# Second attention: the order of the key tiles in a group's second half of queries

## The diff under test

The second half of the causal attention takes its key tiles in the order 0, 4, 1, 5, 2, 6, 3, 7 in place of 0 to 7. The pieces of next group's maxima keep their own order and are spread over the tiles by columns, as they were. In the second half the tile with 256 queries no longer holds a `weigh` back; in the first half it does, as before. The first attention keeps its order (`range(ST)` before; CT is 4 and ST is 8).

```diff
         def key_tiles(c):
-            return range((c + 1) * CT if causal else ST)
+            if causal and c:
+                return [kt for pair in zip(range(CT), range(CT, ST)) for kt in pair]
+            return range(CT if causal else ST)
 
         def first_q(kt, c):
             return max(kt * P - c * CH, 0) if causal else 0
@@ causal_tile @@
                     products = (heads, maxima)[n]
                     had[n] += products[1]
                     make_next(products)
-                if first_q(kt, c) == CH // 2:
+                if c == 0 and first_q(kt, c) == CH // 2:
                     return before + [(g, c, kt)]
                 for step in before:
                     weigh(*step)
```

## The program it belongs to

```python
def _attention(x, Wq, Wk, Wv, Wo):          # 16 heads of 16 channels, s = 1024
    b, s, d = x.shape
    q = (x @ Wq.T).reshape(b, s, H, HD)
    k = (x @ Wk.T).reshape(b, s, H, HD)
    v = (x @ Wv.T).reshape(b, s, H, HD)
    scores = jnp.einsum('bqhd,bkhd->bhqk', q, k) / np.sqrt(HD).astype(np.float32)
    causal = jnp.tril(jnp.ones((s, s), bool))
    scores = jnp.where(causal, scores, jnp.finfo(scores.dtype).min)
    probs = jax.nn.softmax(scores, axis=-1)
    out = jnp.einsum('bhqk,bkhd->bqhd', probs, v).reshape(b, s, d)
    return out @ Wo.T

x = x + _layernorm(_L0_attn_ref(_layernorm(x), ...))
x = x + _layernorm(_L0_ffn_ref(_layernorm(x), ...))      # holds _attention
```

## Baseline

| | |
|---|---|
| median of three runs | 1893.12 us (1888.4 to 1899.69) |
| the profiled execution's own time | 1898.82 us, span 1897.0 us |
| mean granted clock of TensorE | 0.969 |
| PE busy over the span | 1813.6 us (96%) |
| DVE busy | 1331.6 us (70%) |
| ACT busy | 1154.8 us (61%) |
| one exponential of L814, mean of both attentions | 0.590 us |

### Profiler output for the unedited kernel

How to read it: one execution, slowest core, us unless ns; L and a number is a source line. 1 busy time by engine, 2 the same in 40 slices (tenths; PEclk the granted TensorE clock), 3 DMA queues, 4 the chain that set the end, 5 groups by cost and what they waited for, 6 DMA issues and landing times.

```text
span 1897.0 us, 35986 instructions
## 1 busy us (share of the span) xinstructions
PE 1813.6 (96%) x13888; PEld 1019.8 (54%) x13904; DVE 1331.6 (70%) x1914; ACT 1154.8 (61%) x2188; POOL 383.2 (20%) x435
## 2 busy tenths in 40 slices
PE   6998999999999999998998899999999999999997
PEld 5883333333333333333665555555555547888886
DVE  6878889999889998873765677777777723433333
ACT  3330888888888888886332367676766753333332
POOL 5332101000000000001110123232310102344433
PEclk9995999999999999999999699999999979999999
DMA  6594344445334333401689648585655401221110
GB/s 237 204 272 89 63 61 61 60 61 85 52 52 55 52 52 52 63 9 40 232 248 330 93 82 117 89 122 76 85 78 77 67 10 48 68 66 44 44 45 23
DMA packets 176589, 173.71 MB, mean 92 GB/s; under 512 B 80076, under 2 KB 132828, under 8 KB 174396
## 3 DMA queue, kind: packets, MB, share of 16 engines
q1 hardware_dynamic: 172860, 164.09, 43.9%
q0 software_dynamic: 1648, 5.13, 0.8%
q10 hardware_dynamic: 1936, 2.50, 0.4%
HBM read 98.85 MB, written 71.30 MB: 90 GB/s over the span
## 4 chain that ended last, share of the span: by engine, by line
PE 63%; DVE 27%; issue 4%; ACT 3%; DMA 2%; POOL 1%; SPq 1%; POOLq 0%; ACTq 0%; DVEq 0%
DVE rmax L871 22%; PE a_o_ps L991 13%; PE a_s L964 12%; PE a_ring L940 8%; PE g_gate_ps L1959 5%; PE g_down_ps L1998 5%; PE g_up_ps L1959 5%; PE r_pair_ps L536 4%; PE a_ring L978 2%; PE a_s L910 2%; ACT a_p L814 2%; PE r_v_ps L523 1%; PE f_row_ps L1514 1%; PE a_ring L910 1%; DMA k_scr<-f_parts 1%
## 5 line engine op out<-in xcount | busy, mean ns | idle before, releaser
L814 ACT ACTIVATE a_p<-a_s 128x512 f32<-128x512 f32 (+1 forms) x1632 | 878.1, 590 | 293.4 <-PE a_s L964 249.3
L871 DVE TENSOR_REDUCE rmax<-a_ring 128x1 f32<-128x1024 f32 (+3 forms) x944 | 891.0, 966 | 165.7 <-PE a_ring L940 132.3
L991 PE MATMUL a_o_ps<-a_p,v 128*32 128x256 f32 (+3 forms) x5624 | 489.1, 424 | 5.6 <-ACT a_p L814 1.8
L964 PE MATMUL a_s<-q,k 64*128 64x512 f32 (+3 forms) x1132 | 350.7, 400 | 6.6 <-DMA q<-maxparts 2.9
L940 PE MATMUL a_ring<-k,q 62*128 62x512 f32 (+3 forms) x896 | 343.1, 462 | 11.4 <-DVE rmax L871 9.4
L940 PE MATMUL a_ring<-a_k,a_q 62*128 62x512 f32 (+3 forms) x896 | 317.9, 429 | 2.3
L964 PE MATMUL a_s<-a_q,a_k 64*128 64x512 f32 (+3 forms) x1044 | 315.1, 393 | 3.6 <-ACT a_p L814 3.0
L964 PEld LDWEIGHTS a_s<-q,k 64*128 64x128 f32 x1132 | 169.2, 189 | 149.4 <-ACT a_p L814 129.2
L991 PEld LDWEIGHTS a_o_ps<-a_p,v 128*32 128x32 f32 x5624 | 114.4, 108 | 231.1 <-ACT a_p L814 170.9
L964 PEld LDWEIGHTS a_s<-a_q,a_k 64*128 64x128 f32 x1044 | 154.2, 188 | 144.0 <-ACT a_p L814 120.3
L940 PEld LDWEIGHTS a_ring<-k,q 62*128 62x128 f32 x896 | 154.5, 203 | 44.0 <-DVE rmax L871 36.7
(11 more groups left out here) (203 smaller groups left out, 2396.3 us busy)
## 6 DMA issues: line engine op xcount, KB each, us to landing
v<-v_scr SPq DMA_DIRECT2D x64, 256.0 KB, 12.5
q<-q_scr SPq DMA_DIRECT2D x108, 128.0 KB, 7.2
k<-k_scr SPq DMA_DIRECT2D x54, 256.0 KB, 9.1
a_q<-q_scr SPq DMA_DIRECT2D x96, 128.0 KB, 7.3
a_k<-k_scr SPq DMA_DIRECT2D x48, 256.0 KB, 9.3
v_scr<-r_v SPq DMA_DIRECT2D x8, 1024.0 KB, 4.4
q_scr<-r_parts SPq DMA_DIRECT2D x16, 512.0 KB, 4.1
k_scr<-r_parts SPq DMA_DIRECT2D x16, 512.0 KB, 3.1
```

Of the source, the lines that this page charges most:

```text
L814: nc.scalar.activation(probs[j % 2][:, h:h + heads, lo:hi], s_ps[n % SB][:, 0:heads * (hi - lo)].rearrange("p (n w) -> p n w", n=heads), A ...
L871: nc.vector.tensor_reduce(out, scores, AX.X, ALU.max).then_inc(ring_free, 1)
L964: last = nc.tensor.matmul(ps, k[rows, h + i, kt * P:(kt + 1) * P], q[rows, c, h + i, lo:hi], start=not diagonal, stop=not diagonal or i == ...
L991: last = nc.tensor.matmul(o_ps[h * VW:(h + 1) * VW, lo:hi], va[g % VSETS][:, kt, h, :], probs[j % 2][:, h, lo:hi], start=kt == 0 and lo == ...
```

## Expected

No engine saturated, PE and ACT waiting in turn; DVE at 84% was the nearer bound, a second half going from 20.66 to 19.8 us. 0.8 us in each of 16 groups gave 1893 - 13 = 1880 us, 8 in 10 between 1862 and 1898.

## On the chip

Change in run time: +0.53%.

| | before | changed |
|---|---|---|
| median | 1893.12 us (1888.4 to 1899.69) | 1905.21 us (1903.89 to 1915.75) |
| ratio, with 95% interval | | 1.0053 [1.0028, 1.0079] |
| the profiled execution's own time | 1898.82 us | 1903.92 us |
| mean granted clock, mean of the timed runs | 0.9695 (58 runs) | 0.9649 (7 runs) |

The medians of the table lie 12.1 us apart and the ratio says 10 us, 0.53%; what follows goes by the ratio.

What follows compares the result with a forecast made beforehand.

Steps and rivals of the forecast that it cites:

- Mixing the tiles: Second half of the causal attention: alternating whole and diagonal tiles saves about 13 us over 16 groups.
- idle engines taken for a backlog: Second half: ACT and DVE work off a whole tile's backlog during the next masked tile, 20.66 to 19.8 us, 0.8 less.
- The price of the products issued apart: Second half: the joined products (1.28 us) are issued apart again, perhaps 0.1 us more.
- My way to the other side: Tiles 7 and 6 behind whole tiles: PE waits 0.6 us at two places per group, 19 us, 1912 us; slower over 0.5%: 0.14.
- the last group might gain less: Last of the 16 groups: it has no maxima and may gain less than 0.8 us; no size given.

## Looking back

### Why the prediction was wrong

The prediction was 1880 us, faster; measured were 1905.21 us, 0.53% slower. The main cause of the slower time is TensorE's granted clock in the last of the 16 groups: with the changed order there the kernel ran at a lower mean clock, 0.9647 in place of 0.9695, which answers to 7.6 us; when that group's clock was brought to 1.00, the order cost 1.8 us in the whole kernel. Mixing the tiles, from which I forecast 13 us, moved each other group by 0.1 us, the wrong way.

**The step that failed first: idle engines taken for a backlog.** I read that ScalarE was busy 82% in the second half's whole key tiles (those below the diagonal) and 57% in its diagonal tiles, and concluded that the diagonal tiles could work off what the whole ones had piled up, 0.8 us a group by VectorE's busy share. The mixed order filled no idle time: in a second half ScalarE stood idle 6.47 us in both orders (21.05 less 14.58 and 21.15 less 14.68), VectorE 4.40 and 4.46 us. A check was at hand in the windows that I had added up: PE counted as busy in 20.29 us of their 20.66, so that by this count, which hides short waits, only 0.37 us were left to save. (Nor did I take off the 0.1 us that I had named as a cost; 16 times 0.7 us are 11, not 13.) The timelines show no backlog at ScalarE. In the kernel before, ScalarE runs dry at the start of a whole tile and of the diagonal tile behind it alike, and waits for the tile's first scores while PE has just been at the products of the tile before:

```profile
1274.20 2.07 ACT L814 ACTIVATE a_p<-a_s 128x512 f32<-128x512 f32 x4 [0.58 <-PE a_s L964]
...
1277.32 2.13 ACT L814 ACTIVATE a_p<-a_s 128x512 f32<-128x512 f32 x5 [1.05 <-PE a_s L964]
```

In the changed kernel it does so at tile 5 and again at each of the tiles behind it (2, 6, 3 and 7):

```profile
1275.70 1.57 ACT L817 ACTIVATE a_p<-a_s 128x512 f32<-128x512 f32 x3 [0.98 <-PE a_s L967]
...
1277.64 2.07 ACT L817 ACTIVATE a_p<-a_s 128x512 f32<-128x512 f32 x4 [0.37 <-PE a_s L967]
...
1280.68 1.08 ACT L817 ACTIVATE a_p<-a_s 128x512 f32<-128x512 f32 x2 [0.97 <-PE a_s L967]
...
1282.55 2.06 ACT L817 ACTIVATE a_p<-a_s 128x512 f32<-128x512 f32 x4 [0.79 <-PE a_s L967]
...
1285.29 0.60 ACT L817 ACTIVATE a_p<-a_s 128x512 f32<-128x512 f32 x1 [0.68 <-PE a_s L967]
```

Each tile is a round of its own: scores, exponentials meanwhile, then the products with v of the tile before, which leave ScalarE without scores. Only the second tile of the half has no such wait, in either order; there two copies fill ScalarE. The idle time is in the rounds, and their order did not fill it. Measured, the second half took 21.05 us in the old order, 21.15 in the mixed one, and 20.92 with tiles 0, 4, 1, 5, 2, 3 mixed but the short tiles 6 and 7 together at the end; with one more bank for scores and one fewer for the maxima it was 22.65 in the old and 22.93 in the mixed order. (In the last two the ring of maxima was itself short, and a bank for scores beside the full ring was not tried.) What bounds a round from within, the score banks, the ring of maxima or the latencies between the engines, stays open.

**The price of the products issued apart was right in kind and too small.** I put 0.1 us on it; the two blocks take 0.85 + 0.64 us in place of 1.28, 0.2 us more, and the short tiles behind whole ones together with this cost 0.23 us a half, which the gain of 0.13 us from mixing does not pay. My way to the other side, waits of 1.2 us a group at tiles 6 and 7 and a time of 1912 us, came near the time by the wrong road: those places cost 0.23 us, not 1.2.

**The step that was missing: the clock in the last group.** I wrote that the last group might gain less, and looked no further. There PE has no maxima to form, and the granted clock falls from 1.00 (2.4 GHz) to 0.50 (1.2 GHz) in both kernels' traces while they are still in that group's first half of queries, whose order is the same. In the two traces it came back at 1555 us in the old order and at 1564 us in the new. That the time hangs on this clock is shown by three measurements:

- With the changed order in the last group alone the kernel took 1906.47 us, ratio 1.0046 [1.0022, 1.0071], nearly the whole loss from one group of sixteen. With it everywhere but there the ratio was 1.0022 [1.0002, 1.0042]. The intervals overlap, so the split is rough.
- The mean granted clock over the runs is 0.9695 before, 0.9649 with the change and 0.9647 with the order changed in the last group alone. Since 0.01 of clock goes with 15.8 us among the runs of the kernel before, 0.0046 answers to 7.3 us of the 10; the 0.1 us of each steady group makes another 1.5. The runs with the order changed in the last group alone lie only 0.7 us above the line that the kernel before gives for their clock.
- When the last group formed unused maxima like the others, its clock stayed at 1.00, it took 36.79 us in the old order and 36.71 in the changed one, and the kernels took 1891.82 and 1893.57 us. The order's cost shrank from 10 us to 1.8, and both medians lay below those with the group left thin (the ratio of the old order, 0.998 [0.996, 1.0001], just touches 1).

Single traces do not settle this difference between the orders. Of the kernels with unchanged banks and no work added, four traces with the last group in the old order had it at 41.16, 42.88, 42.96 and 44.90 us, at granted clocks of 0.83, 0.76, 0.76 and 0.73; in the changed order two traces had 43.05 us at 0.80 and 46.34 us at 0.71. In either order the group is longer where its clock is lower. That the changed order meets the lower clock more often rests on the mean clocks of the runs, which also hold a second stretch of varying clock, where the second attention begins (0.60 and 0.69 in two traces of the kernel before).

The Trainium skill, "TensorE: Matmul & The Clock Gate", Part 1, says that "the default state is throttled, and activity releases the throttle". The last group agrees with this in direction: 221 matmuls went with 0.76 of the clock, 309 with 1.00. Why the mixed order keeps the lower level longer is open. A guess, which no run tested: before the clock came back, the old order had PE on whole tiles one after another, and the mixed one puts tiles of masks and short matmuls between them. Against it stands the trace with the order changed in the last group alone, where the clock was low for 17 us only. Nor is it known why the clock was also slightly lower (0.9679) with the changed order everywhere but in the last group.

### What to carry to other kernels

Different busy shares of an engine in two kinds of tiles are no backlog to be smoothed. Look in the timeline whether the engine still has work queued when the next tile begins; where it starts each tile with a wait for that tile's first input, as here, expect little from the order of tiles (0.13 us of 21 at best here). And add up the busy time of the fullest engine in the same windows: a forecast that goes below it, while no work is removed, needs a reason.

Look at the thin last round of a pipeline by itself, with its granted clock: here one group of sixteen made nearly the whole difference. And where such a stretch runs at the lower clock, judge it by the clocks of many runs; a single trace of each kernel showed 5 of the 10 us, and one of an experiment showed none.

### What the runs showed of the hardware that was not expected

Added work made a stretch shorter. The last group with the unused scores and maxima took 36.79 us in place of 42.88, at a granted clock of 1.00 in place of 0.76. The kernel's median with it was 1891.82 us, ratio 0.998 [0.996, 1.0001], and its runs lay closer together (1890.45 to 1895.16 us) than those of the kernel before beside it (1887.56 to 1906.59 us).

The clock stayed at 0.50 for some 20 us (1535 to 1555 us) in the kernel before and 27 us (1537 to 1564 us) in the changed one, although PE counts as 97% busy there, 19.86 of 20.50 us and 26.54 of 27.50, and the longest wait of PE in the 10 us ahead of the two falls is 0.5 us:

```profile
1535.00:1555.50 20.50, 19.86 (x84) 9.33 (x83) 1.64 (x3) 9.22 (x18) 0.62 (x1) 0.51 0.03 8
```

```profile
1537.00:1564.50 27.50, 26.54 (x108) 12.15 (x106) 1.89 (x4) 11.02 (x23) 1.24 (x2) 0.52 0.04 11
```

The busy share of the profile, which counts waits under a modelled end and slow matmuls as busy, did not tell here whether the clock would come back.
